# A norm's root on GpSimd, made in two parts between the masks of a 16-head attention pipeline

**Profile.** How to read it: one execution, slowest core, us unless ns; L and a number is a source line. 1 busy time by engine, 2 the same in 40 slices (tenths; PEclk the granted TensorE clock), 3 DMA queues, 4 the chain that set the end, 5 groups by cost and what they waited for, 6 DMA issues and landing times.

```text
span 5153.2 us, 114063 instructions
## 1 busy us (share of the span) xinstructions
PE 4309.6 (84%) x43126; PEld 2583.4 (50%) x43126; DVE 3271.6 (63%) x14115; ACT 2603.5 (51%) x5100; POOL 1814.6 (35%) x3734
## 2 busy tenths in 40 slices
PE   4689999999999999975699999778750079999999
PEld 4545555555555555545544446545520034446777
DVE  3187777777777777733177741699999867762111
ACT  1346777777777777751344544444430034553333
POOL 3255666666666666663132210000100023220000
PEclk9879999999999999986788989888865568998999
DMA  4500000000000000004401000010010000000000
GB/s 125 145 10 2 3 12 2 7 8 2 12 2 2 12 2 7 2 1 114 115 8 38 1 1 13 13 26 16 16 34 0 12 1 1 1 1 3 5 5 7
DMA packets 125108, 101.75 MB, mean 20 GB/s; under 512 B 22384, under 2 KB 103568, under 8 KB 124560
## 3 DMA queue, kind: packets, MB, share of 16 engines
q1 hardware_dynamic: 119952, 85.00, 6.0%
q0 software_dynamic: 4608, 9.45, 0.8%
HBM read 74.56 MB, written 19.86 MB: 18 GB/s over the span
## 4 chain that ended last, share of the span: by engine, by line
PE 58%; DVE 22%; POOL 10%; issue 4%; ACT 4%; DMA 1%; SPq 0%; POOLq 0%; DVEq 0%; ACTq 0%; PEldq 0%
PE ps L1746 6%; PE ps L1738 6%; PE ps L1357 5%; PE ps L1302 5%; PE ps L1502 4%; PE ps L1514 4%; PE ps L1278 4%; PE ps L1317 3%; PE ps L1288 3%; PE ps L1231 3%; PE ps L1543 2%; POOL arena L990 2%; POOL arena L995 2%; PE ps L1187 2%; DVE arena L2824 2%
## 5 line engine op out<-in xcount | busy, mean ns | idle before, releaser
L2294 DVE CUSTOM_DVE_ANT_0 arena<-ps,mask_win 128x256 f32<-128x256 f32 (+1 forms) x3072 | 1006.0, 386 | 156.6 <-PE ps L1302 155.7
L1910 ACT ACTIVATE arena<-ps 128x512 f32<-128x512 f32 (+1 forms) x1536 | 752.7, 544 | 490.0 <-PE ps L1317 487.5
L1317 PE MATMUL ps<-arena 32*64 32x384 f32 (+2 forms) x6144 | 703.1, 475 | 8.4 <-DVE arena L2294 7.1
L1302 PE MATMUL ps<-arena 32*64 32x192 f32 (+2 forms) x12288 | 683.6, 322 | 15.9 <-DVE arena L2294 15.4
L1746 PEld LDWEIGHTS ps<-w,arena 128*128 128x128 f32 x4096 | 544.4, 195 | 265.9 <-issue 223.0
L2174 ACT ACTIVATE arena<-ps,eb 128x512 f32<-128x512 f32 x512 | 351.7, 688 | 548.8 <-PE ps L1738 548.7
L2467 DVE CUSTOM_DVE_ANT_0 arena<-ps,mask_cau 128x512 f32<-128x512 f32 (+3 forms) x1024 | 446.6, 487 | 251.3 <-PE ps L1502 248.8
L2027 ACT ACTIVATE arena<-ps 128x512 f32<-128x512 f32 (+2 forms) x768 | 362.9, 526 | 456.2 <-PE ps L1514 456.1
L990 POOL TENSOR_SCALAR_AFFINE_SELECT arena<-arena 128x1024 f32<-128x1024 f32 x384 | 419.9, 1094 | 491.4 <-ACT arena L1910 486.1
L1746 PE MATMUL ps<-w,arena 128*128 128x128 f32 x4096 | 551.0, 278 | 26.6 <-ACT arena L2174 26.6
L1738 PE MATMUL ps<-arena,w 128*128 128x512 f32 x1024 | 534.5, 605 | 0.4
(11 more groups left out here) (348 smaller groups left out, 7572.2 us busy)
## 6 DMA issues: line engine op xcount, KB each, us to landing
w<-in_L_w_dram SPq DMA_DIRECT2D x160, 256.0 KB, 3.5
ys<-arena SPq DMA_DIRECT2D x10, 512.0 KB, 4.5
hs<-arena SPq DMA_DIRECT2D x16, 256.0 KB, 2.3
w<-in_L_w_dram SPq DMA_DIRECT2D x1, 2048.0 KB
scr_k<-arena SPq DMA_DIRECT2D x8, 256.0 KB, 2.3
scr_v<-arena SPq DMA_DIRECT2D x8, 256.0 KB, 2.9
scr_f<-arena SPq DMA_DIRECT2D x8, 256.0 KB, 3.2
arena<-scr_k SPq DMA_DIRECT2D x8, 256.0 KB, 3.5
```

The costliest lines, as they stand in the source:

```text
L1302: m = pe.matmul(ps[64 * h:64 * h + 64, bank, s.at(v) + lo:s.at(v) + hi], Q[p][r][rows, v, q0:q0 + 64], K[p][r][rows, s.k0 + lo:s.k0 + hi], ...
L1317: m = pe.matmul(out[64 * h:64 * h + 64, :, lo:hi], K[p][r][rows, t.k0 + lo:t.k0 + lo + 64], Q[p][r][rows, 0:2, t.q0 + lo:t.q0 + hi], start ...
L1910: act.activation(PTs[m % L.SLOTS][:, k * w:(k + 1) * w], bank[:, 0:w], exp, scale=-1.0)\
L2294: x = dve.tensor_tensor_reduce(out=seen, in0=bank[:, s.at(v):s.at(v) + s.kw], in1=mask, scale=1.0, scalar=NO_SCORE, op0=ALU.add, op1=ALU.m ...
```

**Starting point.**

| what | us |
|---|---|
| three timed runs | 5151.21, 5178.53, 5182.20 |
| their median | 5178.53 |
| the profiled execution | 5154.96 |
| its span, first to last instruction | 5153.2 |

**Computes.**

```
for l in range(LAYERS):                      # 6
    q, k, v = x @ Wq.T + bq, keys @ Wk.T + bk, keys @ Wv.T + bv
    scores = where(valid, q . k / sqrt(8), min)
    o = softmax(scores) @ v
    x = _ln(x + o @ Wo[l].T + bo[l], ln1_g[l], ln1_b[l])
    ff = gelu(x @ W1[l].T + b1[l]) @ W2[l].T + b2[l]
    x = _ln(x + ff, ln2_g[l], ln2_b[l])      # (x - m) * rsqrt(v + eps) * g + b
```

**Change tried.** The 16 instructions of a unit's root stay the same, in the same order. Behind the select of item 0 POOL now does only the sum, the guess and the first Newton step (`root_begun`, 6 instructions); behind the select of item 1 it does the other two steps and the last two instructions (`root_ended`, 10). The other uses of the root (`newton_rows`, `root_of`) are written with the same helpers and issue what they did.

```diff
+            def sharpen(n, y):
+                w, t = nv[:, 0:n], nt[:, 0:n]
+                chain.link(pool.tensor_tensor(t, y, y, ALU.mult))
+                chain.link(pool.tensor_tensor(t, t, w, ALU.mult))
+                gate(pool)
+                chain.link(pool.tensor_scalar(t, t, -0.5, 1.5, ALU.mult, ALU.add))
+                return pool.tensor_tensor(y, y, t, ALU.mult)
...
-                def root(kind, s):
+                def root_begun(kind, s):
                     at = TPB * (s % BATCHES)
-                    n = L.norm[kind, s]
+                    pool.wait_ge(L.var_ready, L.norm[kind, s] + 1)
+                    guess_rows(TPB, at)
+                    guess_of(TPB, rstd[:, at:at + TPB])
+                    chain.link(sharpen(TPB, rstd[:, at:at + TPB]))
+
+                def root_ended(kind, s):
+                    at = TPB * (s % BATCHES)
                     nb = r1[:, at:at + TPB]
-                    pool.wait_ge(L.var_ready, n + 1)
-                    chain.link(newton_rows(TPB, at))
+                    for _ in range(2):
+                        chain.link(sharpen(TPB, rstd[:, at:at + TPB]))
                     chain.link(pool.tensor_tensor(nb, mv[:, at:at + TPB, 0], rstd[:, at:at + TPB], ALU.mult))
                     pool.tensor_scalar(nb, nb, -1.0, None, ALU.mult).then_inc(L.rstd_ready, 1)
...
                             if i == 0 and normed:
-                                root(kind, b)
+                                root_begun(kind, b)
+                            if i == 1 and normed:
+                                root_ended(kind, b)
```

More of the change, by code:

```diff
@@ L953, in newton_rows, with guess_rows, guess_of @@
             def newton_rows(n, at):
-                chain.add(pool.tensor_scalar(nv[:, 0:n], mv[:, at:at + n, 1], EPS, None, ALU.add))
-                chain.join()
+                guess_rows(n, at)
                 return root_of(n, rstd[:, at:at + n])
-            def root_of(n, y):
[L961 to L973, removed]
+            def guess_rows(n, at):
+                chain.link(pool.tensor_scalar(nv[:, 0:n], mv[:, at:at + n, 1], EPS, None, ALU.add))
+            def guess_of(n, y):
+                gate(pool)
+                chain.link(pool.tensor_scalar(y.bitcast(I32), nv[:, 0:n].bitcast(I32), -0.5, MAGIC, ALU.mult, ALU.add))
+            def sharpen(n, y):
+                w, t = nv[:, 0:n], nt[:, 0:n]
+                chain.link(pool.tensor_tensor(t, y, y, ALU.mult))
+                chain.link(pool.tensor_tensor(t, t, w, ALU.mult))
+                gate(pool)
+                chain.link(pool.tensor_scalar(t, t, -0.5, 1.5, ALU.mult, ALU.add))
+                return pool.tensor_tensor(y, y, t, ALU.mult)
+            def root_of(n, y):
+                guess_of(n, y)
+                for _ in range(2):
+                    chain.link(sharpen(n, y))
+                return sharpen(n, y)
             def rsqrt(n, at=0):
```

**Outcome.** The kernel now needs 1.2% less time.

| | before | with the change |
|---|---|---|
| runs, us | 5178.53, 5151.21, 5182.20, 5176.21 | 5102.91, 5103.77, 5106.75, 5105.09 |
| median | 5177.37 | 5104.43 |
| profiled execution (span) | 5154.96 (5153.2) | 5102.91 (5101.2) |
| first to last values group (the layers) | 277.3 to 2266.0: 1988.7 | 276.3 to 2215.9: 1939.6 |
| the rest of the span | 3164.5 | 3161.6 |

The ratio is 0.9875 with a 95% interval of 0.9852 to 0.9898: 1.25% faster. The two profiled executions are 52 us apart, of which 49 lie in the layers and 3 in the rest.

What follows compares the result with a forecast made beforehand. PE, busy 84%, was taken as the bound, waiting 1.0 us for POOL's second select in 44 stages. 44 x (1.07 - 0.40) = 29.5 plus 12.1 for the clock is 41.6, off 5166.7: 5125 us, range 5092 to 5160.

Steps and rivals of the forecast that it cites:

- PE gains 1.07 us a stage at the values: Values of item 1, unit r = 1: PE starts them at 1438.73 in place of 1439.80, 1.07 us earlier a stage.
- A new wait of about 0.4 us in `up`: At `up` 1 in r = 1: the later root delays `apply` and exponentials, so PE waits 0.3 to 0.5 us.
- The clock, 12.1 us: PE in the layers: eight half-rate stretches go with the 1.0 us wait, 8 x (41.90 - 40.39) = 12.1 us.
- Unit r = 0 costs 0: Masks and `apply` in r = 0 stay covered, but thinly: cost 0, upper bound 0.3 us a stage.
- The sum: Whole run: 44 x (1.07 - 0.40) = 29.5, and 12.1, together 41.6 us less.
- the likeliest case: Whole run: the measurement shows a change within 1%, chance 0.65; forecast 5125 us, 0.8% faster.
- B: At `up`: the new wait isn't there because ACT has room; 59.2 us less, 5107.5 us, 1.1% faster; chance 0.2.
- C: Layers: first half, no clock gain; second, perhaps r = 0 costs 0.3 us; 5137 to 5150 us; chance 0.24.
- D: At `apply`, which becomes the stage's bound: PE loses 1.33 us a stage, 58.5 us, 5225 us, 1.1% slower; chance 0.06.

Runs made afterwards that it cites:

- the second session: The change word for word, run again on the chip of the later experiments against the kernel before: median 5124.88 us of 6, ratio 0.9889.

**Why the prediction was right.**

*PE gains 1.07 us a stage at the values.* Right: no wait is left there, and where nothing else stands in the way a stage is 39.32 us.

*A new wait of about 0.4 us in `up`, over the root, `apply` and the exponentials.* The mechanism is right in every link, as the chain shows. That the mean is near the 0.4 forecast is in part luck. `up` 1 waits 0.45 us in one stage and 0.19 in the next, 0.33 in the mean (39.655 - 39.32). The reckoning knew nothing of POOL's pause; what it reckoned is the stage without the pause, and there the wait is 0.19, below its range of 0.3 to 0.5. Two terms were too long. I had counted 1.19 us from the start of the second select to the root's next instruction; behind a select that needs no wait of its own it came after 1.07 us (1409.34 to 1410.41 in POOL's timeline). And I had put the matmul 0.1 us behind its weight load, where both start at 1415.66. In every second stage the pause adds 0.28 us, which nearly makes up for both.

*The clock, 12.1 us.* Right: no stretch is left between 461 and 2190 us in either profile of the change, and with a wait of 0.57 us in place of 1.0 there was none either. In five profiles of the kernel before there are 5 to 8 stretches in 44 stages, 36 in all, 7.2 in the mean, which makes 10.9 us at 1.51 each; all 36 begin within 0.5 us of the end of the wait of 1.0 us. Why the other waits of the same length are followed by none stays open. The rule of the Trainium skill, "TensorE: Matmul & The Clock Gate", section "Why this matters for your kernels", which warns of longer idle gaps alone, would have left this term out; the measurement speaks against it.

*Unit r = 0 costs 0.* Nearly: its part of the change costs 6.8 us in the layers by the pair of profiles (0.15 us a stage), within the 0.3 that was its bound. It isn't a delay of a mask that costs it: its added semaphore instruction makes two stages 128 instructions long, and so pins the pause to the root in r = 1.

*The sum.* 41.6 us less was forecast. The layers give 47.5 (the mean of before's five profiles, 1987.1, less 1939.65), or 0.92%. The parts make 44 x 0.735 + 12.1 = 44.4, or 43.2 with the mean of 10.9 for the clock. From PE's start-to-start distances the 43 stages from 466 to 2217 us (before's times) give 44.6 of the 47.5, the first stages 0.2, and the last ones 2.7, for which I had set 0. The whole runs gave 73 us in the first session (1.25%) and 52 in the second (1.11%). What is above 47 lies, by the profiles, in no place that the change touches: it goes with the clock behind the layers, where the first four runs of the change had it high (0.896 to 0.897 over the run, against 0.888 to 0.895 in the second session, whose median, 5124.9, is the forecast's own 5125). So the first time, 5104 us, fell into the range, but the likeliest case, within 1%, did not: the first measurement says faster by more than 1%, to which I had given 0.31.

*The rivals.* B (no new wait) named nearly the time that came out, 5107.5 us, but its mechanism isn't there. C's first half is excluded by the clock. D didn't happen. Made real by another edit, a root two selects later, it cost 443 us against the kernel before. The 58.5 us that I had priced were for a smaller delay, in one unit, with no more half-rate stretches than before.

**What to carry to other kernels.**

A wait on the longest chain gives back only its distance to the work beside it (1.07 us a stage here, for a root of 4.9 us). Work that is moved behind something must be followed to who reads its result: here a third of the saving went to the reader, and the cure was to start the work in an earlier idle stretch of its engine. Waits of PE can be dearer than their length, since the clock may fall behind them: 1.1 us more on POOL cost 3.8 us a stage. And when the runs of one kernel differ, compare the stretch that the change touches with the rest: here the layers agree within 7 us while whole runs lie 30 us apart.

**What the runs showed of the hardware.**

TensorE's clock against the length of the wait that recurs once or twice a stage, between 461 and 2190 us: with waits of 0.2 or 0.57 us no half-rate stretch; with 1.0 us 5 to 8 in 44 stages; with 2.2 us, and a second wait of 0.5, one in each stage and a mean granted clock of 0.93; with 3.6 us twice a stage two in each, and 0.90.

GpSimd's root instructions had a pause of 0.28 us more than usual only at each 128th instruction of POOL's record, followed in 0.6 to 0.9 us by an 8 KB transfer of a queue of the kind "instruction": 21 and 22 pauses in the change's two profiles, one with the split in r = 1 alone, three in each of before's five. Whether it costs anything is a matter of which instruction stands there. In the change one added semaphore instruction a stage made it the same instruction of the root in every second stage; the layers are 6.8 us longer with it, of which 21 pauses of 0.28 us make 5.9.
